# Attention behind a chain of adapters, 1 core: the sine product of the query's rotation computed by VectorE

### Which function is being tuned?

```python
q = _rmsnorm(einsum('bsd,ed->bse', x, Wq).reshape(b, s, 32, 128), q_norm_w)
k = _rmsnorm(einsum('bsd,ed->bse', x, Wk).reshape(b, s, 8, 128), k_norm_w)
q, k = _rope(q, pos), _rope(k, pos)
# _rope: concatenate([t1 * cos - t2 * sin, t2 * cos + t1 * sin]), t1 and t2 the halves of 128
scores = where(valid, einsum('bqhd,bkhd->bhqk', q, k_all) * SCALE, -1e30)  # 512 cached + 128 new keys
o = einsum('bhqk,bkhd->bqhd', softmax(scores), v_all)
x = x + einsum('bse,de->bsd', o, Wo)
```

### What does the change do?

VectorE computes the sine product itself, from the PSUM tile and ahead of the cosine product, which overwrites that tile. GpSimd no longer does so. The same diff splits the shared body of a half into `half_even` and `half_odd` for each engine and moves some steps within them: the reciprocal of the last head goes from behind the first mask of the next half to ahead of it, GpSimd scales that last head ahead of its weight and token loads, the last pieces of weights are split ahead of the query's copies, and the query's two copies on ScalarE have a semaphore each. TensorE's order of work stays. The core of it:

```diff
 # VectorE
-            def cosine_q(m, par, s):
+            def sine_q(m, par, s):
 
                 dve.wait_ge(q_raw_ready, 2 * m + s + 1)
                 wait(dve, q_roped, 2 * m + s)
                 if s == 0:
                     dve.wait_ge(turn_loaded[par], 16 * (m // 2 + 1))
+                dve.tensor_tensor(part_s[:], q_ps, turn[par][:, 1:2, :].to_broadcast([P, REP, DH]), ALU.mult
+                                  ).then_inc(q_sine, 1)
+
+            def cosine_q(m, par, s):
+
+                dve.wait_ge(q_sine, 2 * m + s + 1)
                 dve.tensor_tensor(q_ps, q_ps, turn[par][:, 0:1, :].to_broadcast([P, REP, DH]), ALU.mult
                                   ).then_inc(q_cosine, 1)
 
             def sum_q(m, s):
                 wait(dve, q_turned, 2 * m + s)
                 dve.wait_ge(q_cosine, 2 * m + s + 1)
-                dve.wait_ge(q_sine, 2 * m + s + 1)
...
 # VectorE, both new halves
                 if scores:
                     mask_scores(*scores, 0)
-                invert_sum(i, s, REP - 1)
-                if scores:
-                    invert_sum(i + 1, 1 - s, 0)
+                    invert_sum(i + 1, 1, 0)
...
-                low_probs(i, s, 4)
+                low_probs(i, 0, 4)
+                for u, c in splits(phase, 0)[3]:
+                    split_piece(u, c, blk)
                 if scores:
                     mask_scores(*scores, 2)
                 if queries:
-                    low_q(queries[0], s)
-                for u, c in splits(phase, s)[3]:
-                    split_piece(u, c, blk)
+                    low_q(queries[0], 0)
...
                 if scores:
                     mask_scores(*scores, 3)
+                    invert_sum(i + 1, 1, 3)
...
 # GpSimd
-            def sine_q(m, par, s):
-
-                pool.wait_ge(q_raw_ready, 2 * m + s + 1)
-                if s == 0:
-                    pool.wait_ge(turn_loaded[par], 16 * (m // 2 + 1))
-                wait(pool, q_roped, 2 * m + s)
-                settle(pool, m)
-                pool.tensor_tensor(part_s[:], q_raw[:], turn[par][:, 1:2, :].to_broadcast([P, REP, DH]), ALU.mult
-                                   ).then_inc(q_sine, 1)
...
-            def half(j, s, v, k, phase, blk):
-
-                next_weights(phase, s, 0, blk)
-                scale_probs(j - 1, 1 - s, REP - 1)
...
+            def half_even(j, v, k, x, phase, blk):
+
+                if x:
+                    load_tokens(*x)
+                next_weights(phase, 1, 0, blk)
...
+                    scale_probs(j, 1, 2)
+                    scale_probs(j, 1, 3)
...
 # ScalarE
-                act_e.copy(q_h[s][:], ps[:, PT[1]])
+                act_e.copy(q_h[s][:], ps[:, PT[1]]).then_inc(q_high, 1)
+
+            def copy_q(m, s):
+                act_e.wait_ge(q_turned, 2 * m + s + 1)
+                wait(act_e, scored, 8 * m + 4 * s - 4)
                 act_e.copy(q_t[s][:], ps[:, PT[1]]).then_inc(q_taken, 1)
```

More of the change, by code:

```diff
@@ L539, in _ @@
                 pool.wait_ge(x3_stored[i], 16 * NB // 2)
-            for h in range(REP - 1):
+            for h in range(REP):
                 scale_probs(0, 0, h)
@@ L548, in next_weights, with half_odd @@
                     load_weights(pool, LOADS[phase, s, point], blk)
-            def half(j, s, v, k, phase, blk):
-                next_weights(phase, s, 0, blk)
-                scale_probs(j - 1, 1 - s, REP - 1)
-                if v is None:
-                    return
-                if k and s == 1:
+            def half_even(j, v, k, x, phase, blk):
+                if x:
+                    load_tokens(*x)
+                next_weights(phase, 1, 0, blk)
+                if k:
                     rstd_k(k[0])
-                low_v(*v)
-                scale_probs(j, s, 0)
-                next_weights(phase, s, 1, blk)
+                if v:
+                    low_v(*v)
+                    scale_probs(j, 1, 0)
                 if k:
-                    sine_q(*k)
                     low_k(*k)
-                scale_probs(j, s, 1)
+                next_weights(phase, 1, 1, blk)
+                if v:
+                    scale_probs(j, 1, 1)
                 if k:
                     rstd_q(k[0], k[2])
-                next_weights(phase, s, 2, blk)
-                scale_probs(j, s, 2)
+                next_weights(phase, 1, 2, blk)
+                if v:
+                    scale_probs(j, 1, 2)
+                    scale_probs(j, 1, 3)
+            def half_odd(j, v, k, phase, blk):
+                if v:
+                    low_v(*v)
+                next_weights(phase, 0, 0, blk)
+                if v:
+                    scale_probs(j, 0, 0)
+                if k:
+                    low_k(*k)
+                next_weights(phase, 0, 1, blk)
+                if v:
+                    scale_probs(j, 0, 1)
+                if k:
+                    rstd_q(k[0], k[2])
+                next_weights(phase, 0, 2, blk)
+                if v:
+                    scale_probs(j, 0, 2)
+                    scale_probs(j, 0, 3)
             def step(n, par, phase, k):
@@ L572, in step @@
                 m, j = n + 1, 2 * n + 1
[L573 to L576, removed]
+                half_even(j, (n, par, 1), (m, 1 - par, 0) if not last else None,
+                          (n + 2, par) if more(n, 2) else None, phase, k)
+                half_odd(j + 1, (m, 1 - par, 0) if not last else None, (m, 1 - par, 1) if not last else None, phase, k)
             over_steps(pool, step)
@@ L756, in turn_q @@
                     pe.wait_ge(q_low, 1)
+                    pe.wait_ge(q_taken, 1)
                 for h in range(REP):
@@ L771, in score @@
                 pe.matmul(to, q_l[s][:, h], k_h[s][:].rearrange("p j t -> p (j t)"), start=False, stop=True)
-                if h == 0 and s == 0:
-                    pe.wait_ge(k_taken, m + 1)
+                if h == 0:
+                    pe.wait_ge(q_taken, j + 1)
+                    if s == 0:
+                        pe.wait_ge(k_taken, m + 1)
                 pe.matmul(s_ps[:, slot, CACHED:KEYS], q_t[s][:, h], k_new[par][:, s], start=True, stop=True
@@ L778, in turn_probs @@
                 if t == 1:
-                    pe.wait_ge(q_low, min(i + 2, GROUPS) if isinstance(i, int) else i + 2)
+                    queries = min(i + 2, GROUPS) if isinstance(i, int) else i + 2
+                    pe.wait_ge(q_low, queries)
+                    pe.wait_ge(q_taken, queries)
                 else:
@@ L826, in _, with half_even @@
                 score(0, 0, 0, 0, h)
-            def half(i, n, par, s, scores, queries, out_rows, keys=None):
+            def half_even(i, n, par, scores, queries, out_rows):
                 if scores:
@@ L834, in half @@
                     project_out(*out_rows)
-                turn_probs(i, s, 0)
-                turn_probs(i, s, 1)
+                turn_probs(i, 0, 0)
+                turn_probs(i, 0, 1)
                 if scores:
@@ L840, in half @@
                     project_q(*queries, 0, 2)
-                weigh(i, n, par, s, 0)
-                turn_probs(i, s, 2)
+                weigh(i, n, par, 0, 0)
+                turn_probs(i, 0, 2)
                 if queries:
                     project_q(*queries, 2, KD)
[L845 to L848, removed]
+                weigh(i, n, par, 0, 1)
+                turn_probs(i, 0, 3)
+                weigh(i, n, par, 0, 2)
+                turn_probs(i, 0, 4)
                 if scores:
@@ L851, in half, with half_odd @@
                 if queries:
[L852 to L855, removed]
+                    turn_q(queries[0], 0)
+                weigh(i, n, par, 0, 3)
+                weigh(i, n, par, 0, 4)
+                if queries:
                     turn_k(queries[0])
+                if scores:
+                    score(*scores, 3)
+            def half_odd(i, n, par, scores, queries, out_rows, keys):
+                if scores:
+                    score(*scores, 0)
+                if out_rows:
+                    project_out(*out_rows)
+                turn_probs(i, 1, 0)
+                turn_probs(i, 1, 1)
+                if scores:
+                    score(*scores, 1)
+                if queries:
+                    project_q(*queries, 0, 2)
+                weigh(i, n, par, 1, 0)
+                turn_probs(i, 1, 2)
+                if queries:
+                    project_q(*queries, 2, KD)
+                weigh(i, n, par, 1, 1)
+                turn_probs(i, 1, 3)
+                weigh(i, n, par, 1, 2)
+                turn_probs(i, 1, 4)
+                if scores:
+                    score(*scores, 2)
+                if queries:
+                    turn_q(queries[0], 1)
+                weigh(i, n, par, 1, 3)
+                weigh(i, n, par, 1, 4)
                 if keys:
@@ L874, in step @@
                 new_o = [k if phase == p else None for p in (0, 1)]
[L875 to L878, removed]
```

(185 more changed lines are left out.)

8 lines of the change are left out of this document (2 added, 6 removed).

### What did one profiled run look like?

The page is one execution under the profiler, slowest core; times in us unless marked ns, Lnnn a source line. Parts: engine busy times, 40 slices in busy tenths (PEclk is TensorE's granted clock), DMA queues, the critical chain, the costliest instruction groups (busy, mean ns, idle before and its releaser), DMA issues.

```text
span 1583.7 us, 30866 instructions
## 1 busy us (share of the span) xinstructions
PE 1477.1 (93%) x7100; PEld 1141.9 (72%) x7100; DVE 984.2 (62%) x1997; ACT 805.5 (51%) x2090; POOL 614.2 (39%) x794
## 2 busy tenths in 40 slices
PE   7999999997699999999999989999999899999997
PEld 4467774456478788777888877778787777878885
DVE  5367871022377666677767667776666767666664
ACT  1111111002466666676666657666666666666663
POOL 1000000000344555555545555555554555455551
PEclk9999999999799999999999999999999999999999
DMA  9201011118212121332221123311112332221101
GB/s 224 81 27 40 26 63 66 37 49 314 56 48 50 52 51 51 105 100 77 50 69 48 51 77 102 103 50 52 52 51 63 122 86 74 51 53 51 51 11 53
DMA packets 127454, 112.37 MB, mean 71 GB/s; under 512 B 86962, under 2 KB 108467, under 8 KB 124643
## 3 DMA queue, kind: packets, MB, share of 16 engines
q1 hardware_dynamic: 114610, 73.03, 17.1%
q0 software_dynamic: 7408, 31.63, 6.3%
q10 hardware_dynamic: 5312, 6.29, 1.1%
HBM read 102.49 MB, written 8.39 MB: 70 GB/s over the span
## 4 chain that ended last, share of the span: by engine, by line
PE 68%; issue 8%; DVE 8%; POOL 7%; ACT 5%; DMA 2%; DVEq 1%; ACTq 0%; POOLq 0%; SPq 0%
PE ps L644 11%; PE ps L646 11%; PE ps L645 11%; POOL part_s L502 5%; PE ps L786 5%; PE ps L675 5%; DVE pt_l L1313 3%; PE ps L804 2%; PE ps L659 2%; PE ps L801 2%; PE ps L802 2%; PE ps L771 2%; PE ps L769 2%; PE ps L770 2%; PE ps L774 2%
## 5 line engine op out<-in xcount | busy, mean ns | idle before, releaser
L508 POOL TENSOR_SCALAR prob<-prob,rden 128x640 f32<-128x640 f32 x256 | 204.8, 800 | 251.3 <-DVE rden L1307 251.3
L990 ACT ACTIVATE prob<-ps,negmax 128x640 f32<-128x640 f32 x256 | 204.6, 799 | 182.6 <-DVE negmax L1302 182.1
L1313 DVE TENSOR_TENSOR pt_l<-ps,pt_h 128x512 fp32r<-128x512 f32 x320 | 215.2, 685 | 56.5 <-ACT pt_h L996 56.4
L1302 DVE CUSTOM_DVE_ANT_0 ps<-ps,mask,rs_q 128x640 f32<-128x640 f32 x256 | 222.3, 887 | 13.9 <-issue 8.0
L996 ACT CAST pt_h<-ps 128x512 fp32r<-128x512 f32 x320 | 175.5, 583 | 66.7 <-PE ps L786 66.6
L786 PE MATMUL ps<-ident,prob 128*128 128x128 f32 x1280 | 182.5, 273 | 6.1 <-POOL prob L508 6.1
L786 PEld LDWEIGHTS ps<-ident,prob 128*128 128x128 f32 x1280 | 155.7, 140 | 40.1 <-POOL prob L508 6.9
L502 POOL TENSOR_TENSOR part_s<-q_raw,turn 128x512 f32<-128x512 f32 x64 | 82.9, 1296 | 262.0 <-ACT q_raw L969 262.0
L644 PE MATMUL ps<-w_h,x_hl 128*128 128x512 f32 x384 | 164.4, 428 | 7.0 <-DVE w_l L1228 3.5
L515 POOL TENSOR_TENSOR k_l<-kc,k_h 128x512 fp32r<-128x512 f32 x64 | 82.1, 1283 | 182.3 <-ACT k_h L1002 182.3
L646 PE MATMUL ps<-w_h,x_hl 128*128 128x512 f32 x384 | 152.6, 397 | 0.0
(11 more groups left out here) (185 smaller groups left out, 3123.5 us busy)
## 6 DMA issues: line engine op xcount, KB each, us to landing
vc<-in_v_cache SPq DMA_DIRECT2D x512, 32.0 KB, 1.7
kc<-in_k_cache SPq DMA_DIRECT2D x512, 32.0 KB, 1.8
x_hl<-x_scratch POOLq DMA_DIRECT2D x30, 512.0 KB, 3.9
w<-in_w SPq DMA_DIRECT2D x9, 1024.0 KB, 7.1
turn<-turn_scratch SPq DMA_DIRECT2D x32, 256.0 KB, 3.3
w_raw<-in_wq POOLq DMA_DIRECT2D x6, 1024.0 KB, 5.7
w_raw<-in_wo POOLq DMA_DIRECT2D x6, 1024.0 KB, 5.6
w_gu<-in_w_gu SPq DMA_DIRECT2D x11, 512.0 KB, 3.3
```

The source lines that it names most:

```text
L508: pool.tensor_scalar(prob[s][:, h], prob[s][:, h], rden[:, s, h:h + 1], 1.0, ALU.mult, ALU.mult).then_inc(prob_ready, 1)
L990: act_e.activation(prob[s][:, h], s_ps[:, h % 2, 0:KEYS], ACT.Exp, bias=negmax[:, s, h:h + 1], scale=-1.0, accum_out=den[:, s, h:h + 1]).t ...
L1302: dve.tensor_tensor_reduce(x, x, mask[par][:], rs_q[:, s, h:h + 1], 3.4e38, ALU.add, ALU.min, negmax[:, s, h:h + 1]).then_inc(masked, 1)
L1313: dve.tensor_tensor(pt_l[x][:], ps[:, PT[t % 2]], pt_h[x][:].bitcast(F32), ALU.subtract).then_inc(pt_low, 1)
```

### How long did it take before?

| | before |
|---|---|
| median of 3 runs | 1586.17 us |
| the profiled execution, its own time | 1585.39 us |
| its span | 1583.7 us |
| PE busy | 1477.1 us (93%) |
| PE weight loads busy | 1141.9 us (72%) |
| VectorE busy | 984.2 us (62%) |
| ScalarE busy | 805.5 us (51%) |
| GpSimd busy | 614.2 us (39%) |
| chain that ended last, PE | 68% |
| the same, issue / VectorE / GpSimd / ScalarE | 8% / 8% / 7% / 5% |
| the same, sine product on GpSimd (L502) | 5% |
| sine product on GpSimd, 64 times | 82.9 us busy, 1296 ns each |
| mean granted TensorE clock | 0.99 |

### What was expected?

TensorE was taken to set the attention's time, stopping for the query in nearly every half. With 6 to 12 us off and 3 to 6 us on, it took 2 to 6 us off net: 1582 us, range 1569 to 1597 us.

### Faster or slower?

The edit cost 1.7% of the run time.

The changed kernel takes 1613.94 us in the median of four runs (1609.1 to 1615.98), the kernel before beside it 1586.5 us. The ratio is 1.0171, with a 95% interval of 1.0132 to 1.021: slower by 27 us. The profiled execution after the change is the fastest of the four, so differences between the two profiles are a little smaller than that.

A forecast was written before the change was run, and what follows sets the result against it.

The forecast's parts named there:

- what the product brings: Query's path in each half: 1.29 us of GpSimd leave, 0.70 us of VectorE enter; 6 to 12 us off over 64 halves.
- The 59 us for which VectorE had waited for GpSimd: VectorE's waits for GpSimd in the query's rotation, 58.8 us in all: forecast mostly filled, not saved.
- The two terms of the prediction: Query's shorter path, 6 to 12 us off; seam of the halves, 3 to 6 us on; net taken as 2 to 6 us off.
- the price of the seam: Between halves: mask 1.1 us later, exponential and addition some 0.7 us later; 0.05 to 0.1 us a half, 3 to 6 us.
- the addition was the only way: At the seam: the net sum counted the delay only through VectorE's addition, which TensorE's next projection waits for, 3 to 6 us.
- its rival: Late mask makes VectorE and ScalarE reach the query 0.2 us late per half beyond the gain: 1599 us; slower by over 0.5%: 0.22.

### Why was the prediction wrong?

**The main cause.** The sine product on VectorE did not make the kernel slower. The order of one tiny instruction did: the reciprocal of the last head, moved from behind the first mask of the next half to ahead of it. That makes VectorE's addition of an output product late, and TensorE's next projection waits for this addition: 18.4 us of idle time in all, and none before the change. With that order alone put back in the changed kernel it took 1584.6 us instead of 1613.9 us, and with that order alone moved in the kernel before it took 1625.7 us instead of 1589.6 us (some 10 us of that stand in two halves, at the starts of two blocks, where VectorE waits longer; why it does stays open). The reciprocal itself is 0.16 us. What it does is stand in VectorE's queue and wait 0.95 us for an exponential, a time that the mask of the next half had filled.

**Right: what the product brings.** The prediction took 1.29 us of GpSimd off the query's path and put 0.70 us of VectorE on it, and found only 0.1 to 0.2 us a half, 6 to 12 us, because the cosine product had been hidden beside the sine product. With the sine product moved alone the kernel took 1580.65 us beside 1589.61 us, a ratio of 0.9952 (0.9931 to 0.9972), 9 us by the medians. In the changed kernel the sum of the query starts 1.56 us behind the copy, and was at 1.63 us. The 59 us for which VectorE had waited for GpSimd were filled, as forecast, and not saved. (The two terms of the prediction, 6 to 12 us off and 3 to 6 us on, give 0 to 9 us off; it took 2 to 6.)

**Wrong: the price of the seam.** The seam is the place where one half passes to the next. The prediction saw the reordering there and its path (late mask, late exponential, late addition, late projection), and priced it at 0.05 to 0.1 us a half, 3 to 6 us in all. That is the step that failed. With the reciprocal put back alone the changed kernel took 29 us less (1613.94 less 1584.61; 32 us by the ratios 1.0171 and 0.9967), 0.46 us a half in the mean of 64. At a seam read in both traces, three numbers went into that. The mask was forecast 1.1 us late and was 1.55 us late, since between the start of the reciprocal and that of the mask there are 0.46 us more. The addition was forecast 0.7 us late and came 1.11 us late; forecast and trace take off the same 0.4 us between mask and addition, so the missing 0.46 us makes up the error. And the slack ahead of TensorE's projection is 0.64 us (the addition ended at 1104.75, the projection began at 1105.39), so a delay of 0.7 us costs almost nothing, and one of 1.11 us costs 0.5 us. The medians of 60 seams agree: 1.07 us late, 0.73 us of slack, the projection 0.42 us later. An error of 0.4 us on the delay made the cost nearly five times the upper end of the forecast, because what lies over the slack is paid in nearly every half.

**Wrong, too: that the addition was the only way.** The prediction's sum let the delay reach TensorE through that addition alone. The late query, as a second way, stood in its rival, at 0.2 us a half beyond the gain and 1599 us. When the addition was put ahead of the reciprocal that waits, and GpSimd's low part of the keys made to wait for VectorE's rotated key, so that the two did not collide, the kernel took 1599.9 us (1622.05 us with the collision): about half of the loss came back. The rest lay in the even halves, where VectorE also rotates the key: the median one took 19.20 us, against 18.65 us with the reciprocal put back, while the median odd one was down to 16.17 against 16.15 us. TensorE's idle time ahead of the query's turn was 59.1 us instead of 40.6 us. The rival had the late mask and the sign, but too little of the cost: the kernel lost 0.43 us a half (27 us over 64).

**Not the cause.** Putting the last weight splits back as well gave 1583.9 us instead of 1584.6 us. The other moves (the order of GpSimd's work, the two semaphores and TensorE's waits on them) were not tried alone. With the reciprocal put back the changed kernel differs from the kernel before by them and by the sine product, and is at 0.9967, where the sine product alone is at 0.9952. The intervals overlap, and the median halves are the same (18.65 and 16.15 us against 18.68 and 16.16 us). Most of the difference stands around the starts of the third and the fourth block: the halves that open them took 24.5 and 24.6 us against 22.8 and 23.5 us. There VectorE's products of the key are stretched beside GpSimd, as told below.

**How the profile says it.** VectorE was busy for 62% of the span before and 64% after, and the loss is not in its busy time. The Trainium skill, in "Perfetto Trace Analysis", section Optimization Strategy, advises to look for the gaps of the contended engine and to ask which semaphore, and which instruction behind it, ends them. This trace agrees: TensorE's gap ahead of the projections, 26.8 us against 7.0 us before, 18.4 us of it by a releaser that had none before, named the addition, and VectorE's rows ahead of the addition, in the timeline, named the reciprocal with its wait of 0.95 us.

### What carries over to other kernels?

In an engine's queue a short instruction that waits for another engine costs its wait, and all behind it pays. Put work that is ready in front of it, as the mask was here, and look along the queue for the first instruction that the bottleneck waits for. To price a delay, take it serially (each wait, each handing over) and subtract the slack read from the rows; near the slack, a forecast needs both to a tenth of a microsecond. And when an experiment removes a wait and the time gets worse, look for an instruction whose duration, not its start, has changed.

### What did the runs show of the hardware?

**Two engines, one after the other.** A VectorE sum with both inputs in SBUF (128x128, 0.28 us alone) that starts 0.1 to 0.2 us behind a GpSimd subtraction of 1.31 us lasts until 0.15 us past its end: 1.37 us, 23 times in the kernel that did the addition ahead of the waiting reciprocal, and never in the kernels before and after the change. (Low parts of weights, 0.68 us with two SBUF inputs, were stretched beside GpSimd in both, to 1.17 us before and 1.63 us after.) VectorE's products and low parts with one input in PSUM were not stretched: before the change each cosine product kept its 0.70 us beside GpSimd's sine product of 1.29 us. In the kernel with the reciprocal put back, a few of VectorE's products of the key (two SBUF inputs, 0.34 us) were stretched so too, up to 1.35 us. The Trainium skill says this in "SBUF — State Buffer", section Who interferes with whom: an instruction of VectorE with two SBUF inputs contends with one of GpSimd that reads SBUF, and the one that starts first holds the port they share for its whole length, while the other is blocked in full. The trace agrees, with 1.37 us against 0.28 us.

**The clock behind a long stop.** In the kernel before with the reciprocal moved alone, TensorE stood idle for 4.89 us at the start of the third block, and the granted clock was lower afterwards. By stretches (busy us of PE, PEld, DVE, ACT and POOL, then PEclk, DMA share, GB/s):

```profile
941.00:956.00 15.00, 12.66 (x66) 10.30 (x64) 5.80 (x13) 5.62 (x17) 7.33 (x12) 1.00 0.44 144
956.00:969.00 13.00, 9.31 (x35) 7.55 (x36) 7.14 (x19) 6.64 (x20) 3.52 (x4) 0.74 0.09 24
```

The mean of 0.74 mixes the two levels of 1.2 and 2.4 GHz: from 959 to 965 us the granted clock was 0.50, the lower level, and from 967 us on it was 1.00 again. The first matmul behind the stop, at 959.69 us, took 0.79 us. At the start of the fourth block the stop was 5.81 us, and the clock was 0.50 behind it too. In the changed kernel the stops at these places were 2.69 and 2.81 us, the clock stayed at 1.00, and the first matmul took 0.50 us.
